# Max and mean over a node's edges: window sums against a scan whose rows are stored and gathered

**Profile.** The page is one execution under the profiler, slowest core; times in us unless marked ns, Lnnn a source line. Parts: engine busy times, 40 slices in busy tenths (PEclk is TensorE's granted clock), DMA queues, the critical chain, the costliest instruction groups (busy, mean ns, idle before and its releaser), DMA issues. The chain is left out here.

```text
span 12586.8 us, 222630 instructions
## 1 busy us (share of the span) xinstructions
PE 8214.6 (65%) x42262; PEld 6642.0 (53%) x42262; DVE 7741.4 (62%) x26450; ACT 4536.7 (36%) x12797; POOL 8316.3 (66%) x8824
## 2 busy tenths in 40 slices
PE   4444444554444446778787778898988875556556
PEld 3333333343333333577777766666666665555555
DVE  4666666556666667788788877555555564444444
ACT  2555555545555553455555534111111120000001
POOL 0777777547777771577777733777777707777774
PEclk9999999999999996799999988777778767777776
DMA  5111111111111113555555522333333331111112
GB/s 112 30 28 28 28 28 28 24 33 28 28 28 28 28 28 97 153 161 160 159 161 160 161 55 57 103 104 103 102 102 105 91 88 52 52 52 52 52 52 72
DMA packets 959166, 948.71 MB, mean 75 GB/s; under 512 B 331976, under 2 KB 783991, under 8 KB 945020
## 3 DMA queue, kind: packets, MB, share of 16 engines
q0 software_dynamic: 292864, 549.20, 17.6%
q1 hardware_dynamic: 627360, 376.69, 10.1%
q10 hardware_dynamic: 38272, 17.06, 0.7%
HBM read 848.04 MB, written 96.67 MB: 75 GB/s over the span
## 5 line engine op out<-in xcount | busy, mean ns | idle before, releaser
L1113 POOL DMA_INDIRECT rows<-table,idx x3328 | 3227.2, 970 | 1534.1 <-issue 897.6
L1286 PE MATMUL window<-hot,rows 128*66 128x128 f32 x6656 | 1736.4, 429 | 810.1 <-ACT hot L1261 415.1
L1099 POOL DMA_INDIRECT rows<-kv_rows,idx x1664 | 1635.8, 983 | 861.6 <-issue 469.2
L1113 POOL DMA_INDIRECT rows<-h_rows,idx x1664 | 1596.4, 959 | 812.0 <-issue 478.8
L1113 POOL DMA_INDIRECT rows<-zs_rows,idx x1664 | 1636.7, 984 | 517.9 <-issue 494.6
L1286 PEld LDWEIGHTS window<-hot,rows 128*66 128x66 f32 x6656 | 1267.1, 226 | 1014.1 <-DVE acc L1196 942.0
L1175 DVE SCALAR_TENSOR_TENSOR picked<-consts,local,acc 128x128 f32<-128x128 f32 x3328 | 1130.8, 344 | 856.2 <-issue 839.2
L1261 ACT ACTIVATE hot<-hot,weight,minus 128x128 f32<-128x128 f32 x3328 | 1369.8, 482 | 384.0 <-DVE rescale L1236 363.2
L2374 PE MATMUL window<-hot,rows 128*128 128x128 f32 x3328 | 917.2, 369 | 880.2 <-DMA rows<-h_rows,idx 752.6
L2357 DVE TENSOR_TENSOR acc<-acc,window 128x256 f32 x1664 | 701.8, 422 | 1131.0 <-PE window L2375 1059.4
L1254 ACT ACTIVATE hot<-consts,local 128x128 f32<-128x128 f32 x3328 | 1052.3, 386 | 778.9 <-PE window L1286 778.9
(11 more groups left out here) (239 smaller groups left out, 15900.4 us busy)
## 6 DMA issues: line engine op xcount, KB each, us to landing
q_win<-q_rows SPq DMA_DIRECT2D x1664, 64.0 KB
start<-start_row SPq DMA_DIRECT2D x104, 1024.0 KB
rows<-table,idx POOLq DMA_INDIRECT x3328
rows<-kv_rows,idx POOLq DMA_INDIRECT x1664
rows<-zs_rows,idx POOLq DMA_INDIRECT x1664
rows<-h_rows,idx POOLq DMA_INDIRECT x1664
x<-xn SPq DMA_DIRECT2D x300, 62.5 KB
x<-x SPq DMA_DIRECT2D x300, 62.5 KB
```

Source lines behind the costliest of these rows:

```text
L1099: pool.indirect_dma_start(out=rows[slot][:, k, :], out_offset=None, in_=table[:, :], in_offset=bass.IndirectOffsetOnAxis(ap=idx[slot][:, k ...
L1113: pool.indirect_dma_start(out=rows[slot][:, k, :], out_offset=None, in_=table[:, :], in_offset=bass.IndirectOffsetOnAxis(ap=idx[:, g * G + ...
L1286: nc.tensor.matmul(window[0:ROW1, k % 4, 0:P], rows[before][:, k, :], hot[k // QUAD % 2][:, k % QUAD, :], start=True, stop=True).then_inc( ...
```

**Starting point.**

| | us |
|---|---|
| time, median of 3 (lowest, highest) | 12590.94 (12589.84, 12591.54) |
| time of the profiled execution | 12589.76 |
| span of the profiled execution | 12586.8 |
| busy: TensorE matmul, VectorE, ScalarE, GpSimd | 8214.6, 7741.4, 4536.7, 8316.3 |

**Task.**

```python
# layer 3, h = relu(layernorm(x))
msgs = z[edge_dst] @ Wd + z[edge_src] @ Ws + edge_weight[:, None] * ww[None, :] + bm
agg = jax.ops.segment_max(msgs, edge_dst, num_segments=n)
agg = jnp.where(deg[:, None] > 0, agg, 0)
hidden = jax.nn.relu(z @ W1a + agg @ W1b + b1)
x = x + (hidden @ W2 + b2)
# layer 4, h = relu(layernorm(x))
sums = jax.ops.segment_sum(h[edge_src], edge_dst, num_segments=n)
x = x + sums / jnp.maximum(counts, 1.0)[:, None]
```

**Change tried.** Both passes become one function, `edges_scan`, with a running maximum or a running sum along the edges; the transposed-back rows, one per edge, are stored to `scan_rows` in DRAM. `prepare` stores three more arrays. `nodes_first` computes, from a histogram of the chunks' first nodes and a gather of 100 x 125 chunk rows, the row of each node's last edge (`end_at`), the degree and whether a node has edges. `nodes_fifth` and `nodes_last` gather those rows in place of reading `acc`. The max pass now adds the edge weight's term on VectorE, by rows; four slots replace three in both passes.

```diff
 # prepare, per tile of 128 chunks
-            LOADS, STORES, STEPS = 4, 8, 9
+            LOADS, STORES, STEPS = 5, 11, 9
+                        sp.dma_start(weights[slot][:], chunk_rows(weight_row, c)).then_inc(raw_in[slot], 16)
+                        put(chunk_rows(keep_row, c), keep[slot][:])
+                        put(dst_chunks[ds(c * P, P), :], flt[slot][:, 0, :])
+                        put(weight_cols[:, ds(c * P, P)], loc_out[slot][:, 2, :])
...
 # nodes_first: SyncE ahead of its loads, GpSimd, VectorE ahead of its loop
+                    sp.dma_start(chunk_first[:], dst_chunks[:, 0:1].rearrange("(c p) a -> p (c a)", p=P),
+                                 allow_slow_non_contiguous=True).then_inc(chunk_first_in, 16)
...
+                    pool.wait_ge(end_chunks_ready, 1)
+                    for b in range(TILES):
+                        pool.indirect_dma_start(out=chunk_dst[:, b, :], out_offset=None, in_=dst_chunks[:, :],
+                                                in_offset=bass.IndirectOffsetOnAxis(ap=end_chunk_at[:, b:b + 1], axis=0)
+                                                ).then_inc(ends_in[b // BT], 16)
...
+                    dve.wait_ge(chunk_first_in, 16)
+                    firsts = spread(chunk_first[:], [1, CTILES], [0, TILES + 1])
+                    placed.link(nc.vector.tensor_tensor(from_tile, firsts, spread(const("tile_first"), [0, CTILES], [1, TILES + 1]), ALU.is_ge))
+                    nc.vector.tensor_tensor(in_tile, from_tile[:, :, 0:TILES], from_tile[:, :, 1:TILES + 1], ALU.subtract)
...
+                    nc.vector.tensor_tensor(hot_node, spread(iota, [0, CTILES], [1, NT]), spread(node_in_tile[:], [1, CTILES], [0, NT]),
+                                            ALU.is_equal).then_inc(hot_nodes_ready, 1)
+                    dve.wait_ge(histogram_ready, 1)
...
+                    nc.vector.tensor_copy(end_chunk_at[0:NT, :], end_chunk[:]).then_inc(end_chunks_ready, 1)
...
 # nodes_first: VectorE behind its loop
+                    for n in range(BATCHES):
+                        mine = slice(n * BT, (n + 1) * BT)
+                        dve.wait_ge(ends_in[n], 16 * BT)
+                        found = chunk_dst[0:NT, mine, :]
+                        placed.link(nc.vector.tensor_tensor(found, found, spread(const("node_of", NT)[:, mine], [1, BT], [0, P]), ALU.is_le))
+                        placed.link(nc.vector.tensor_reduce(upto[:, mine], found, axis=AX.X, op=ALU.add))
...
+                    nc.vector.tensor_copy(end_at[0:NT, :], end_row[:, 1:TILES + 1]).then_inc(ends_ready, 1)
...
 # edges_max, edges_mean: both now edges_scan(of_max, table)
+        SLOTS = 4
+                    def store(g, slot):
+                        sp.wait_ge(copied, (g + 1) * QUADS)
+                        sp.dma_start(scan_rows[ds(g * GE, GE), :].rearrange("(c e) f -> e c f", e=P), by_edge[slot][:]).then_inc(stored[slot], 16)
...
+                        if not isinstance(g, int) or g >= SLOTS:
+                            store(g - SLOTS, slot)
+                        sp.dma_start(link[slot][:], over_partitions((start_row if of_max else keep_row)[edges], P)).then_inc(link_in[slot], 16)
...
+                            if of_max:
+                                dve.wait_ge(rows_in[slot][j], gathered(g, slot, SLOTS) + 16 * QUAD)
+                                for k in range(j * QUAD, (j + 1) * QUAD):
+                                    last = nc.vector.scalar_tensor_tensor(rows[slot][:, k, :], w_edge[:], edge_w[slot][:, k:k + 1], rows[slot][:, k, :],
+                                                                          ALU.mult, ALU.add)
...
+                            ops = (ALU.add, ALU.max) if of_max else (ALU.mult, ALU.add)
                             nc.vector.tensor_tensor_scan(
+                                state[j % 2][:], link[slot][:, j * QUAD * P:(j + 1) * QUAD * P], message[j % 2][:],
+                                state[(j + 1) % 2][:, QUAD * P - 1:QUAD * P], *ops).then_inc(scanned, 1)
...
+                            nc.scalar.activation(by_edge[slot][:, j * QUAD:(j + 1) * QUAD, :], turned[j % 2][:], ACT.Copy).then_inc(copied, 1)
...
+                                last = nc.tensor.transpose(message[j % 2][:, k * P:(k + 1) * P], rows[slot][:, j * QUAD + k, :], ident)
...
+                                last = nc.tensor.transpose(turned[j % 2][:, k, :], state[j % 2][:, k * P:(k + 1) * P], ident)
...
 # new, called in nodes_fifth (used = dst_ready) and nodes_last (used = out_ready)
+    def gather_ends(pool, ends, used):
+        S = len(ends)
+        for b in range(TILES):
+            wait(pool, used, b - S + 1)
+            pool.indirect_dma_start(out=ends[b % S][:], out_offset=None, in_=scan_rows[:, :],
+                                    in_offset=bass.IndirectOffsetOnAxis(ap=end_at[:, b:b + 1], axis=0)).then_inc(ends_in[b % S], 16)
 # nodes_fifth
+                        sp.dma_start(has[s][:], over_partitions(has_edges[ds(b * NT, NT)], C_IN)).then_inc(z_in[s], 16)
...
-                            chain.link(nc.vector.scalar_tensor_tensor(agg[s][:], dst_ps[s], b_m[:], acc[:, 0, cols], ALU.add, ALU.add))
-                            nc.vector.scalar_tensor_tensor(agg[s][:], acc[:, 1, cols], 0.0, agg[s][:], ALU.is_gt, ALU.mult).then_inc(agg_ready, 1)
+                            nc.vector.scalar_tensor_tensor(agg[s][:], dst_ps[s], b_m[:], has[s][:], ALU.add, ALU.mult).then_inc(agg_ready, 1)
...
-                            nc.tensor.matmul(dst_ps[s], w_dst[:], z_T[s][:], start=True, stop=True).then_inc(dst_ready, 1)
+                            nc.tensor.matmul(dst_ps[s], w_dst[:], z_T[s][:], start=True, stop=False)
+                            pe.wait_ge(ends_in[s], i * 16 + 16 + ends_before[s])
+                            nc.tensor.matmul(dst_ps[s], ends[s][0:NT, :], ident[0:NT, 0:NT], start=False, stop=True).then_inc(dst_ready, 1)
...
 # nodes_last: ScalarE's copies and TensorE's transposes of acc are gone
+                            nc.vector.scalar_tensor_tensor(xn[s][:], ends[s][0:NT, :], rdegree[:, ds(i * S + s, 1)], x[s][:],
+                                                           ALU.mult, ALU.add).then_inc(out_ready, 1)
```

More of the change, by code:

```diff
@@ L29 @@
 NT = 125
+TILES = 100
 BANK = 512
@@ L81, in build @@
     NW = N + P
-    assert NG >= 2 * SLOTS
+    assert NG >= 2 * SLOTS and N == NT * TILES
     _, CONST = constants()
@@ L142, in over_partitions, with groups_loop @@
         return bass.AP(ap.tensor, ap.offset, [[0, n], *[list(d) for d in ap.ap]])
-    def groups_loop(eng, body):
-        turns = (NG - SLOTS - 1) // SLOTS
-        for g in range(SLOTS):
+    def groups_loop(eng, body, slots=SLOTS):
+        turns = (NG - slots - 1) // slots
+        for g in range(slots):
             body(g, g)
         with eng.Fori(0, turns) as i:
[L151 to L154, removed]
+            for slot in range(slots):
+                body(i * slots + (slots + slot), slot)
+        for g in range(slots * (turns + 1), NG):
+            body(g, g % slots)
     def turns_loop(eng, turns, body):
@@ L190, in link, with uses, begin_pass, gathered @@
             self.settle(apart)
-    def uses(g, slot):
-        return g // SLOTS if isinstance(g, int) else (g - slot) // SLOTS
+    def uses(g, slot, slots=SLOTS):
+        return g // slots if isinstance(g, int) else (g - slot) // slots
+    rows_in = [[nc.alloc_semaphore(f"rows_in{n}_{j}") for j in range(QUADS)] for n in range(SLOTS + 1)]
+    rows_before, rows_after = [0] * (SLOTS + 1), [0] * (SLOTS + 1)
+    def begin_pass(slots=SLOTS):
+        rows_before[:] = rows_after
+        for slot in range(slots):
+            rows_after[slot] += len(range(slot, NG, slots)) * (16 * QUAD)
+    def gathered(g, slot, slots=SLOTS):
+        return uses(g, slot, slots) * (16 * QUAD) + rows_before[slot]
+    ends_in = [nc.alloc_semaphore(f"ends_in{n}") for n in range(5)]
+    ends_before = [0] * 5
     dst_row = dram("dst_row", (EP + 2,), i32)
@@ L207, in build @@
     start_row = dram("start_row", (EP,))
+    keep_row = dram("keep_row", (EP,))
+    dst_chunks = dram("dst_chunks", (NCH, P))
+    scan_rows = dram("scan_rows", (EP, C_IN))
+    has_edges = dram("has_edges", (N,))
     one_seg = dram("one_seg", (NCH,))
@@ L242, in prepare @@
             flt = [sbuf(ctx, f"flt{n}", [P, 4, P]) for n in slots]
+            keep = [sbuf(ctx, f"keep{n}", [P, P]) for n in slots]
             start = [sbuf(ctx, f"start{n}", [P, P]) for n in slots]
@@ L528, in _ @@
                     parts_loop(dve, TURNS, part)
+                    for n in range(BATCHES):
[4 more added lines that the diff above has]
+                        placed.link(nc.vector.tensor_reduce(upto[:, mine], found, axis=AX.X, op=ALU.add))
+                    placed.link(nc.vector.scalar_tensor_tensor(upto[:], end_chunk[:], float(P), upto[:], ALU.mult, ALU.add))
```

(129 more changed lines are left out.)

243 lines of the change are left out of this document (86 added, 157 removed).

**After the run.** The edit hardly moved the run time (+0.44%).

The kernel after takes 12640.03 us (12632.05 to 12658.55), the kernel before 12589.6 us on the same chip: ratio 1.0044, 95% interval [1.0033, 1.0055], so 50 us or 0.4% slower. The direction was forecast, the size (124 us) was not. The profiled execution took 12644.16 us, its span is 12642.3 us.

A forecast was written before the change was run, and what follows sets the result against it. The prediction took GpSimd's issue of gathers to bound both passes; its terms summed as 22 + 70 + 35 + 5 + 12 - 20 = 124 us, so 12,715 us, slower by 1%, range 12,640 to 12,800.

The forecast's parts named there:

- What bounds the passes: Max and mean pass: GpSimd's own issue bounds both (494.6 of 517.9 us idle in the max pass); VectorE and TensorE only follow.
- How much a quieter VectorE gives the gathers: Both passes: max pass at 959 ns per gather would give back about 40 us; 20 us taken.
- its way to the other side: Both passes: every gather falls to 1.245 us, 65 us back; fifth and first phases hide most; 12,580 us; faster 0.07.
- The first node phase: Position calculation ahead of its loop, about 30 us; compare and sum, degrees and store behind it; with it plus 70.
- Preparation: Before the first node phase: DMA 0.98 busy, four more 64 KB transfers per tile make its 140 us about 22 longer.
- The fifth node phase: TensorE 83% busy at clock 0.65 gains a matmul per tile, 48 us, less one VectorE step: plus 35.
- The last node phase: Last phase: changes from 117 us to about 125 us of gathers, plus 5.
- The stores of every row: Both passes: writing every scanned row adds DMA traffic no gather waits for, and about 12 us of draining.
- Phases the change does not touch: Six phases that the change leaves alone: the forecast had 0 us of difference.

**Why the prediction had the direction right and the size wrong.**

The kernel became 50 us slower. In the traces the change adds 89 us to preparation and three node phases that run end to end (46 of it the computation of each node's last row) and gives back 73 us in two passes that GpSimd's gathers bound; another 40 us appear in phases that the change does not touch. With the computation of the last rows left out, the kernel took 12595.79 us against 12599.06 us of the kernel before: that computation is as large as the whole loss. The direction was right for a reason that the forecast gave, but the phases that the change acts on lose only 16 us on balance; the other 40 were not foreseen.

- **What bounds the passes: right.** The forecast said that GpSimd's issue of 1,664 gathers bounds each pass, and that the work of VectorE and TensorE only follows. The passes lost all their window matmuls, window adds and one-hots, and became shorter by 52 and 21 us only, of some 2,160 and 2,115. What those engines no longer do did not come back as time of theirs.

- **How much a quieter VectorE gives the gathers: the step that failed most.** The forecast took 20 us off for both passes and priced the full effect, 65 us, only as its way to the other side. The gathers' busy time fell by 53.0 us in the max pass (984 to 952 ns each) and by 26.5 us in the mean pass (959 to 943 ns): 79.5 us, four times the term. The reason is one instruction, the comparison that makes four one-hots at once, which reads two operands from SBUF for 0.67 us. A gather whose issue begins under it is held up until about the comparison's end, by up to half a microsecond. Shown from both sides: with such a comparison put back beside the scans, its result unused, the gathers took 1012 and 967 ns and the two passes 140 us more; with one of its operands moved to PSUM in the kernel before, for one of two buffers of the transposed-back rows, they took 946 ns in both passes and the kernel 12514.67 us, 89 us below before. The 952 ns left in the max pass are not the shortest either: 78 of its gathers took over 1.0 us, each begun under the addition of the edge weight's term, which the change moved to VectorE. The trace before had the main cause in sight: the means of 984 and 959 ns differ between two passes that issue the same instruction, and the timeline shows gathers of 0.94 us among some of 1.43.

  The Trainium skill has a rule that fits, in SBUF — State Buffer, section "Who interferes with whom": a VectorE instruction with two SBUF inputs contends with a GpSimd instruction that reads SBUF, one with at most one SBUF input outside the two-port modes does not. By that rule a comparison with one operand in PSUM leaves the gathers alone, and the trace agrees: with the operand in PSUM none of 480 gathers in 600 us of the max pass took over 1.0 us, where 64 of 467 had.

- **The first node phase: right in kind, 46 us for 70.** The forecast had 30 us ahead of the loop and 40 behind it. The first table store came 24.5 us into the phase and not 11.3 (13 us later), the loop took 141.4 us for 135.8 (6 us more), and from the last table store to the phase's end it took 29.6 us for 2.2 (27 us more). With the computation left out the phase took 150.5 us, so nearly all of the 46 is its doing. A compare or a sum took 3.49 us for 3,200 elements, 1.09 ns each; the forecast had scaled an instruction of 686 ns for 512, 1.34 ns each, and so multiplied a fixed part along (about 0.15 us, an estimate from these two lengths).

- **Preparation: 12 us for 22.** The forecast let DMA go on at the rate before. It was as busy between 60 and 100 us (0.96, 0.98 before) but moved 176 GB/s for 153, and the extra transfers cost about half of their share of bytes.

- **The fifth node phase: 11 us for 35.** The added matmul was there (52.4 us busy), but TensorE's busy time rose by only 15 us, from 239.7 to 255.0, at a mean granted clock of 0.69 for 0.65, and one VectorE step of 29 us left the chain. No wait for the gathered rows shows on TensorE; 14.3 us of waiting for the new `has_edges` rows do. No run separates these.

- **The last node phase: 20 us for 5.** The forecast took the 100 gathers, 125 us, as the new bound, and set them against a stretch of 117 us, where the whole phase had taken 123.3. They were not the bound: GpSimd was busy 94.5 us of 143 and waited 30.8 us for VectorE, and VectorE waited 83.6 us for the rows of x, 58.7 before. The groups of that phase after:

```profile
L2245 POOL DMA_INDIRECT ends<-scan_rows,end_at x100 | 94.5, 945 | 52.6 <-DVE xn L2486 30.8 <-issue 21.8
L2486 DVE SCALAR_TENSOR_TENSOR xn<-ends,rdegree,x 125x128 f32<-125x128 f32 x100 | 35.0, 352 | 111.6 <-DMA x<-x 83.6 <-DMA ends<-scan_rows,end_at 27.5 <-issue 0.4
```

  SyncE's load of x is issued behind the store of the same buffer, and that issue took 466 ns in the median for 269 before. Over 100 tiles that is about the 20 us, an estimate; that it is the cause was argued and not tried, and why the issue is slower was not tried either.

- **The stores of every row: cheap, as forecast.** Taking the gathers' busy time from each pass leaves 526.1 us before and 526.7 after in the max pass, 519.3 and 525.1 in the mean pass: 6 us more in all, for the 12 of draining that were forecast, with 109 MB more written in each pass.

- **Phases the change does not touch: 40 us that the forecast had at none.** Of these, 29 lie in the three edge passes ahead of the max pass (first GAT pass -8, second +14, transformer pass +24) and 11 in the fourth node phase. In the edge passes it is again the gathers: the same number of them was busy 28 us longer, here the two GAT passes together and the transformer pass, first before, then after.

```profile
L1113 POOL DMA_INDIRECT rows<-table,idx x3328 | 3227.2, 970 | 1534.1 <-issue 897.6 <-DMA idx<-src_idx 520.4 <-PE window L1286 116.1
L1099 POOL DMA_INDIRECT rows<-kv_rows,idx x1664 | 1635.8, 983 | 861.6 <-issue 469.2 <-DMA idx<-src_idx 354.9 <-PE window L1558 37.5
```

```profile
L1239 POOL DMA_INDIRECT rows<-table,idx x3328 | 3233.1, 971 | 1279.4 <-issue 906.2 <-DMA idx<-src_idx 265.6 <-PE window L1412 107.6
L1225 POOL DMA_INDIRECT rows<-kv_rows,idx x1664 | 1658.2, 997 | 861.5 <-issue 473.3 <-DMA idx<-src_idx 354.7 <-PE window L1684 33.5
```

  Why the gathers of unchanged programs became longer stays open. The second GAT pass took 2142 to 2151 us in five kernels with the old programs and 2160 to 2165 in three with the new; the fourth node phase 605 to 612 and 616 to 619; the transformer pass 2176 to 2183 and 2167 to 2202, so that part of it varies among kernels with the same programs. The SBUF addresses of the change alone, and its DRAM addresses alone, left the kernel at 12599 and 12603 us for 12603 before; the two placements together, or a detail of the programs, were not tried. The recorded clock is not the reason: seven executions of the kernel after with a mean granted clock of 0.61 took 12643 us in the median, three with 0.80 took 12640.

So the sum had 124 us where the trace has 55.5: preparation and the node phases were 43 us too high (132 for 89), the passes 65 too low in gain (8 for 73), and 40 us came from where nothing was forecast. The first two errors pulled the same way, 108 us; that the total missed by only 68 is the luck of the third.

**What to carry to other kernels.**

Where GpSimd's gathers bound a stage, look at their lengths one by one: a mean above the shortest can be time, and the VectorE instruction under which the long ones begin tells which operand to try in PSUM (here one edit of that kind, 89 us, beat the rewrite of two passes). Beyond that, the work taken off the engines that only follow gave nothing (the gathers became 79.5 us shorter, the passes 73), while the work put into a short phase that nothing overlaps cost 46 us there. Price a long instruction from its elements and a fixed part, not by scaling a short one.

**What the runs showed of the hardware.**

- A gather's issue on GpSimd that began under VectorE's 0.67 us comparison, both operands in SBUF, was held up: with more than 0.15 us of the comparison to run, it ended 0.81 to 0.82 us after the comparison did (66 gathers in 600 us of the max pass), so that it took up to 1.47 us in that pass for 0.94 undisturbed. One that had begun before the comparison kept 0.94 to 0.95 us (79 gathers). Under the same comparison with one operand in PSUM none of the pass's 1,664 took over 0.98 us.
- TensorE's granted clock and the length of its matmuls in the profile did not go together in one phase. In the first GAT pass the clock was 1.00 before and 0.50 after, the levels of 2.4 and 1.2 GHz, with 4,160 matmuls that took 996.90 and 997.31 us in all, here first before, then after:

```profile
308.00:2471.00 2163.00, 996.90 (x4160) 736.57 (x4160) 1330.75 (x6659) 1215.36 (x3433) 1622.62 (x1664) 1.00 0.16 29
```

```profile
366.00:2522.00 2156.00, 997.31 (x4160) 737.16 (x4160) 1335.65 (x6660) 1215.53 (x3433) 1614.57 (x1664) 0.50 0.16 29
```

  The profile models where a matmul ends, so these lengths do not show at which rate TensorE ran. What they stand beside is measured: the pass, which GpSimd's gathers bound, was no longer at the lower recorded clock (2155.9 us) than at the higher (2163.7).
